# Three weight pieces moved from the last projection chunks into attention's steps

**Profile.** The page is one execution under the profiler, slowest core; times in us unless marked ns, Lnnn a source line. Parts: engine busy times, 40 slices in busy tenths (PEclk is TensorE's granted clock), DMA queues, the critical chain, the costliest instruction groups (busy, mean ns, idle before and its releaser), DMA issues.

```text
span 827.8 us, 17050 instructions
## 1 busy us (share of the span) xinstructions
PE 752.8 (91%) x4304; PEld 627.2 (76%) x4305; DVE 563.4 (68%) x1565; ACT 456.5 (55%) x931; POOL 403.0 (49%) x440
## 2 busy tenths in 40 slices
PE   4997989769999999799999999997999999999981
PEld 3775645358898898467888888885888888888871
DVE  1586887517878888887767666674676677667762
ACT  2475432247777775347556656554565556656540
POOL 5142346656675653005355545552555455555533
PEclk9999989877999999989999999999999999999995
DMA  9999626898777763564868415637211124741111
GB/s 300 353 388 391 229 97 221 295 293 290 246 242 244 242 217 111 203 226 175 322 208 317 123 28 203 223 104 304 45 26 26 27 32 162 281 136 27 27 21 13
DMA packets 51069, 153.55 MB, mean 185 GB/s; under 512 B 9700, under 2 KB 25188, under 8 KB 44596
## 3 DMA queue, kind: packets, MB, share of 16 engines
q1 hardware_dynamic: 39156, 125.54, 42.2%
q0 software_dynamic: 8448, 11.72, 8.2%
q10 hardware_dynamic: 3392, 15.47, 5.2%
HBM read 98.99 MB, written 48.71 MB: 178 GB/s over the span
## 4 chain that ended last, share of the span: by engine, by line
PE 65%; DMA 12%; DVE 11%; issue 4%; SPq 4%; ACT 2%; POOL 2%; ACTq 0%; DVEq 0%; POOLq 0%
PE banks L1571 9%; PE banks L1573 8%; PE banks L1572 8%; PE banks L1589 5%; PE banks L1590 5%; PE banks L1591 5%; PE banks L1580 4%; DMA raw_part<-expert_weights 4%; PE banks L1353 3%; PE banks L1437 3%; PE banks L1465 3%; PE banks L1475 3%; DMA up_sb<-weight_hi 2%; DMA weight_lo<-raw_part 2%; DMA up_sb<-expert_rows 2%
## 5 line engine op out<-in xcount | busy, mean ns | idle before, releaser
L1571 PE MATMUL banks<-up_sb,xsT_hi 128*128 x352 | 142.7, 405 | 5.5 <-issue 3.3
L865 ACT ACTIVATE hid<-banks 128x512 f32<-128x512 f32 x88 | 52.7, 599 | 169.9 <-PE banks L1573 169.9
L1573 PE MATMUL banks<-up_sb,xsT_lo 128*128 x352 | 138.1, 392 | 0.0
L1572 PE MATMUL banks<-up_sb,xsT_hi 128*128 x352 | 137.6, 391 | 0.0
L574 POOL TENSOR_TENSOR raw_part<-raw_part,hi_part 128x512 fp32r<-128x512 f32 x72 | 90.0, 1272 | 70.2 <-DVE resid L941 41.0
L1250 DVE SCALAR_TENSOR_TENSOR hid<-gate_sb,hid 128x512 f32<-128x512 f32 x88 | 74.6, 847 | 70.9 <-ACT gate_sb L866 69.5
L1589 PE MATMUL banks<-down_sb,hidT_hi 128*128 x352 | 104.2, 296 | 2.6 <-ACT banks L860 2.6
L1590 PE MATMUL banks<-down_sb,hidT_hi 128*128 x352 | 100.5, 285 | 0.0
L1591 PE MATMUL banks<-down_sb,hidT_lo 128*128 x352 | 100.4, 285 | 0.0
L658 POOL TENSOR_TENSOR y_norm<-y_norm,down_sb 128x256 f32<-128x256 f32 x44 | 32.4, 737 | 118.9 <-DVE y_norm L1294 118.9
L666 POOL DMA_INDIRECT out<-y_out,x_token x44 | 70.4, 1600 | 37.3 <-POOL y_out L663 33.4
(11 more groups left out here) (215 smaller groups left out, 1731.5 us busy)
## 6 DMA issues: line engine op xcount, KB each, us to landing
raw_part<-expert_weights SPq DMA_DIRECT2D x36, 512.0 KB, 6.3
weight_hi<-hi_part SPq DMA_DIRECT2D x36, 512.0 KB, 5.3
weight_lo<-raw_part SPq DMA_DIRECT2D x36, 512.0 KB, 4.9
up_sb<-weight_hi SPq DMA_DIRECT2D x12, 1024.0 KB, 7.3
up_sb<-weight_lo SPq DMA_DIRECT2D x12, 1024.0 KB, 10.3
up_sb<-expert_rows SPq DMA_DIRECT2D x8, 1024.0 KB, 14.1
x_in<-patch_rows ACTq DMA_DIRECT2D x11, 672.0 KB, 8.8
xT<-patch_cols ACTq DMA_DIRECT2D x11, 666.0 KB, 8.0
```

Of the source, the lines that this page charges most:

```text
L865: A(hid[:, c, :], bank[2 * c][:, :], ACT.Gelu).then_inc(S["gelu_c"], 1)
L1571: mm(dst, xsT[0][:, par, k, :], up_weight(e, t, 0, at, 512), start=False, stop=True, skip_group_check=True)
L1572: mm(dst, xsT[0][:, par, k, :], up_weight(e, t, 1, at, 512), start=False, stop=True, skip_group_check=True)
L1573: ins = mm(dst, xsT[1][:, par, k, :], up_weight(e, t, 0, at, 512), start=False, stop=True, skip_group_check=True)
```

**Starting point.**

| | us |
|---|---|
| median of 3 runs | 831.23 |
| lowest, highest | 829.45, 831.8 |
| the profiled execution's own time | 829.62 |
| its span in the profile | 827.8 |
| TensorE busy | 752.8 (91%) |
| VectorE busy | 563.4 (68%) |
| ScalarE busy | 456.5 (55%) |
| GpSimd busy | 403.0 (49%) |

**Reference program.**

```python
h = tok(x)                          # layernorm, 768 -> 256, layernorm, class token, positions: 64 images x 37 tokens
n = layernorm(h)
ct_q, ct_kv = n @ Wd_q + b, n @ Wd_kv + b
query = heads(ct_q @ Wu_q + b) + heads(rope(ct_q @ Wq_r + b))
key   = heads(ct_kv @ Wu_k + b) + heads(rope(n @ Wk_r + b))
value = heads(ct_kv @ Wu_v + b)
h = h + softmax(query @ key.T / scale) @ value @ Wo + b
n = layernorm(h)
c = top-2 softmax weights of n @ Wr + br, scattered over 8 experts
y[e] = layernorm(n + (gelu(n @ Wi[e]) * sigmoid(n @ Wg[e])) @ Wo[e]) * gamma[e] + beta[e]   # biases left out here
out = h + sum over e of c[:, e] * y[e]
```

**Change tried.** Chunks 4 and 5 carry no pieces any more, and attention's steps begin with piece 14 and not with piece 17, so that 22 steps carry one piece each. The number of pieces, their sizes and their order stay the same. The loop on SyncE is written so that a chunk may have no piece.

```diff
-PROJECT_PARTS = {0: (9,), 1: (10,), 2: (11, 12), 3: (13,), 4: (14, 15), 5: (16,)}
-PARTS_BEFORE = 17
+PROJECT_PARTS = {0: (9,), 1: (10,), 2: (11, 12), 3: (13,), 4: (), 5: ()}
+PARTS_BEFORE = 14
...
             for c in range(CHUNKS):
                 mine = PROJECT_PARTS[c]
                 move_turned(2 * c)
-                parts(mine[0])
+                for q in mine[:1]:
+                    parts(q)
                 move_turned(2 * c + 1)
                 for q in mine[1:]:
                     parts(q)
```

**After the run.** Run time went down by 1.3%.

The kernel after took 820.98 us (median of 4 runs, 820.02 to 821.9) against 831.51 us before (829.45 to 835.14). The ratio is 0.9869, with a 95% interval of 0.9832 to 0.9905: about 11 us less. The profiled execution took 821.0 us, with a span of 819.2 us against 827.8 us, so 8.6 us of span are there to be explained.

The account below looks back on a forecast made before the run. The prediction took SyncE's queue to bound the end of the projections. A gain of 9.3 us less 1.6 us for pieces in attention and 1 us for later stores and loads gave 6.7 us, so 824.5 us, range 819.5 to 829 us.

Parts of the forecast that it names:

- SyncE's queue bounds that stage: End of the projections: SyncE issues almost without a gap, last query move leaving at 177.65 us, its DMA landing at 185.45 us.
- ScalarE gets to the last chunk's latents sooner: End of the projections: ScalarE no longer waits for two pieces' loads before the last chunk's latents; no size given.
- Last move issued about 9.3 us earlier: SyncE's list at the projections' end: without the issues of three pieces, the last query move leaves about 9.3 us earlier.
- Landing near 176 us: Last query move, awaited by VectorE's step 2: lands near 176 us, not much earlier, since moves before it keep their length.
- Three more pieces cost attention 1.6 us: Attention steps 19 to 21 take three more pieces; one norm batch now gets a piece, costing about 1.6 us.
- its price of a piece: Attention steps with a norm batch: two took 16.2 us with pieces and 14.55 us without, so about 1.6 us.
- Later stores and first-expert loads add about 1 us: Behind the added pieces: later stores and the first expert's loads may add about 1 us.
- The strongest way to the other side: Attention's end: last piece stored some 20 us later, first expert's loads wait, their rounding delays routing 12 us; about 834 us.

**Why the prediction was right, and where its terms were off.**

The main cause of the outcome is the order of SyncE's list. In the kernel before, the issues of three weight pieces stood between the last moves of turned keys and queries, and VectorE waited 11.5 us for the last of those moves at attention's step 2; after, the pieces stand behind the moves, and the wait is 2.9 us. Putting two of the query moves into ScalarE's list, with every piece left in place, cut the wait to 2.7 us (3.7 us of the difference because VectorE itself came later), brought the scores of attention's group 3 forward by 6.8 us (197.50 to 190.69) and the time to 0.9915 of the kernel before; taking the last latents ahead of the rounding on ScalarE, with SyncE's list unchanged, left a wait of 10.0 us and a ratio of 0.9993. So the claim that SyncE's queue bounds that stage was right, and the time forecast, 824.5 us in a range of 819.5 to 829 us, held the measured 820.98 us. That it came so near is partly luck, since two larger errors, told below, cancelled.

Not separated by any run is what ScalarE gained by losing the pieces. The scores of group 1 start 3.2 us earlier after the change; before, they waited for ScalarE's copy of the queries, which stood behind the rounding of a piece whose load ScalarE had waited 2.6 us for. The prediction named such a gain, that ScalarE gets to the last chunk's latents sooner, and gave it no price.

Point by point:

- *Last move issued about 9.3 us earlier.* It was 11.35 us (177.65 to 166.30). The pieces' own 9.3 us were right. What was left out is that the moves get faster too: the three last ones took 9.71 us to issue before (3.90, 3.21, 2.60) and 7.96 us after (one more run has each of the two lists in this stretch: 10.91 us in the kernel before with extra matmuls on TensorE, 7.74 us in the kernel after with one store moved at attention's end). The prediction held them at their old length.
- *Landing near 176 us.* VectorE's step 2 began at 172.1 us. From the end of the last move's issue to that was 5.4 us before (180.25 to 185.67) and 3.2 us after, when the first piece's store left only 1.0 us behind that issue. So what the prediction put at 9.3 us was 13.6 us at VectorE: it took away the pieces' issue time but left their weight on the transfers that remained. It also kept the last move as the limit, and after the change TensorE is the limit there: the scores that VectorE needs end only 0.9 us ahead of step 2.
- *A slow step behind the wait.* This was not in the sum. From VectorE's step 2 to the scores of group 3 was 11.8 us before and 9.7 us after, 2.1 us more, so that TensorE gained 15.7 us there. Before, TensorE came out of 5.9 us of idling and ran the step from group 2 to group 3, busy throughout, in 10.1 us at a granted clock of 0.59; after, it took 6.0 us at 1.00. With extra matmuls in the wait of the kernel before, the step still took 9.3 us: its scores ran at the upper level, then TensorE idled 1.4 us for the probabilities and ran at 0.50 again for some 3 us. So the wait cost more than its own length, by the lower clock behind it and by the softmax chain filling up again; how the two share the 4.1 us isn't settled.
- *Three more pieces cost attention 1.6 us.* Up to the last scores they cost about 0.1 us: the steps from group 19 to 20 and from 20 to 21, which have a piece only after, took 8.10 and 6.56 us, and 8.00 and 6.55 us before. In all, attention from group 3 to the last was 1.6 us shorter after (125.4 against 126.9 us). Steps with a norm batch come in two lengths, 7 to 8 us and 9.6 to 10.1 us; the execution before had two long ones (9.57 and 9.68 us) and the one after had one (10.05 us). One of the two long ones, 9.68 us, lies in the 16.2 us from which the prediction took its price of a piece. What decides between the lengths wasn't tried, so these 1.6 us are not put down to the change.
- *Later stores and first-expert loads add about 1 us.* This term was far too small: the routing gave back 6.8 us (from the last scores to the slot table 37.4 us before, 44.2 us after). The strongest way to the other side had named the right origin, the last piece stored some three steps later and the first expert's loads behind it, but the wrong victim. ScalarE's rounding of those loads was not late at all; it began 17.2 us earlier (340.50 to 323.29), as much as attention ended earlier. What was late was a small store of normalized rows that stands behind the five loads in the same list, before the change as after. With the last pieces in the list until 310.36 us, it left 7.0 us after its rows were written and not 1.2 us, and landed 11.7 us later; VectorE waited 4.2 us for its buffer, and TensorE, idle for 3.8 us, took up the counts of tokens at a granted clock of 0.52; from there to the slot table the other 2.6 us were lost. With that store put ahead of the loads, the distance was 37.4 us again and the kernel took 813.46 us, 0.9811 of the kernel before.

The two errors had opposite signs, 17.2 us gained up to attention's end (1.6 us of it inside attention and not put down to the change) where the sum had about 8, and 6.8 us plus 1.8 us lost behind it where the sum had 1, which is why the total came out only 3.5 us from the forecast. The last 1.8 us, from the slot table to the end, were not isolated; 1.1 us of them fall ahead of the first expert matmul, where the granted clock was 0.63 to 0.73 against 0.72 to 0.81 before.

**What to carry to other kernels.**

A list of DMAs issued in program order is a queue of priorities: put what an engine waits for ahead of what only has to be done some time, and look at every item that ends up behind the ones you move. When bulk transfers leave a stretch, count a gain for the transfers that stay, in issue and in landing, and not only the issue time that goes. When work is pushed later in one stage, follow everything that stands behind it in the same list: here the large loads lost nothing, and the price was paid by the small store right behind them, whose buffer an engine wanted back.

**What the runs showed of the hardware.**

- A late move of four DMAs took 2.6 to 3.9 us to issue on SyncE in the kernel before, with pieces in between, 2.58 to 2.80 us for the three that followed each other after, and 5.1 and 5.7 us when SyncE and ScalarE issued moves at the same time beside the pieces. On SyncE alone single moves right behind a piece's load took as long (5.80 us in the run with the store put ahead), so the two queues are not shown to be the reason. The Trainium skill's page "DMA: Bandwidth & Descriptors", section "Rules for kernel authors", says that spreading DMAs over issuing engines brings no bandwidth and only saves issue time of the sequencer. The run with two moves on ScalarE fits that: neither of its late moves was issued faster, and its gain of 0.85% came with the new order.
- A store of one group's normalized rows took 11.72 us to report when five loads had been issued right ahead of it in the same list, where the median from issue to landing over the stores to that tensor in that execution was 4.1 us. The same page, section "Queues, rings and completion order", says that each DMA engine takes the descriptors of a ring in order and that a completion's increment lands only behind that engine's earlier writes. The trace fits that, with 11.72 us behind the loads and no wait once the store went ahead of them.
- With six extra matmuls of 512 columns in the wait (twelve instructions in the trace), TensorE's granted clock was 1.00 from 182.3 to 190.8 us; after 1.36 us of idling it was 0.50 until 194.0 us, and 0.82 over the 9.3 us from the scores of group 2 to those of group 3.
